# Row batches of one pair, scores led by a pair, table matmuls in idle times, and a bias on GpSimd

## The edit

`row_batches` makes every batch one pair, 16 in place of 10 per attention, and the loads of later stacks move to every second batch. In groups 1 and 2 `score_order` puts 4 units of the group's first pair ahead of the second pair's. `keep_warm` multiplies constant tables (a 128x128 identity by 512 columns, bf16) into a PSUM bank that is not in use: 14 times at the start of three norms and at the end of the rotary operands, 18 times near the end of the second attention's operands, and 3 times behind each side item that comes before the first score. The bias of the rotary projection goes from VectorE to GpSimd, one quarter behind each of the splits 4 to 7. Numbers of the ordering model change with it.

```diff
+WARM_NORM, WARM_LOADS = 14, 18
+def keep_warm(core, pe, bank, times):
+    for _ in range(times):
+        pe.matmul(bank, field(core.masks, MASKS, "ident"), core.masks[:, 0:CW], start=True, stop=True)
...
 # stage_norm: warm is 0 in the rotary attention's norm, WARM_NORM in the three others
             def _(pe):
+                keep_warm(core, pe, turned_ps[:, 0, :], warm)
                 for c in range(CHUNKS):
...
 # stage_operands, TensorE
             if rotary:
                 turn(CHUNKS - 1)
+                keep_warm(core, pe, proj_ps[:, 0, 0:2, :], WARM_NORM)
+            else:
+                pe.wait_ge(v_ready.sem, v_ready.at(CHUNKS - 1))
+                keep_warm(core, pe, v_ps[:, CHUNKS % 2, :], WARM_LOADS)
...
+WARM_SIDE = 3
+LEAD, LED = 4, 3
 def row_batches():
-    ends = [(0, 1), (1, 2)], [(PAIRS - 2, PAIRS - 1), (PAIRS - 1, PAIRS)]
-    return ends[0] + [(p, p + 2) for p in range(2, PAIRS - 2, 2)] + ends[1]
+    return [(p, p + 1) for p in range(PAIRS)]
...
-    middle = [(g, i, j) for g in range(1, GROUPS - 1) for i in range(units) for j in range(GROUP)]
-    return by_pair(0) + middle + by_pair(GROUPS - 1)
+    def led(g):
+        first, second = ([(g, i, j) for i in range(units) for j in pair] for pair in ((0, 1), (2, 3)))
+        out = first[:PAIR * LEAD]
+        for n in range(0, PAIR * units, PAIR):
+            out += second[n:n + PAIR] + first[n + PAIR * LEAD:n + PAIR * LEAD + PAIR]
+        return out
+    middle = [(g, i, j) for g in range(LED, GROUPS - 1) for i in range(units) for j in range(GROUP)]
+    return by_pair(0) + [x for g in range(1, LED) for x in led(g)] + middle + by_pair(GROUPS - 1)
...
-SPLIT_NS, ROWS_NS, PICK_NS = 3000.0, 5700.0, 1000.0
+SPLIT_NS, ROWS_NS, PICK_NS = 1300.0, 5700.0, 1000.0
...
-EARLY_PE = ((3200.0, 450.0), (4500.0, 450.0), (8500.0, 900.0), (10500.0, 900.0), (21000.0, 450.0), (22500.0, 450.0))
-EARLY_ROOT = 14000.0
+EARLY_PE = ((2800.0, 450.0), (3300.0, 450.0), (6000.0, 900.0), (7000.0, 900.0), (16000.0, 450.0), (18000.0, 450.0))
+BIAS_FROM = 4
+EARLY_ROOT = 10000.0
...
 # Early
+    def add_bias(self, pool, c):
+        xc = self.core.x[:, CHUNK * c:CHUNK * (c + 1), :]
+        pool.tensor_tensor(xc, xc, self.bo[:, None, :].to_broadcast([P, CHUNK, P]), ALU.add).then_inc(self.biased.sem, 1)
+        pool.wait_ge(self.biased.sem, self.biased.at(c + 1))
...
     def add(self, dve, banks):
-        if self.bo is not None:
-            for c in range(CHUNKS):
-                xc = x[:, CHUNK * c:CHUNK * (c + 1), :]
-                last = dve.tensor_tensor(xc, xc, self.bo[:, None, :].to_broadcast([P, CHUNK, P]), ALU.add)
-            last.then_inc(self.biased.sem, 1)
         self.copy_sums(dve, banks)
...
 # stage_attend, TensorE
-            for item in PE_ORDER:
+            first_score = min(n for n, item in enumerate(PE_ORDER) if item[0] == "score")
+            for n, item in enumerate(PE_ORDER):
...
                     side(item)
+                    if n < first_score:
+                        keep_warm(core, pe, score_slot(n), WARM_SIDE)
...
 # GpSimd
                     split_batch(item[1])
+                    if early and early.bo is not None and 0 <= item[1] - BIAS_FROM < CHUNKS:
+                        early.add_bias(pool, item[1] - BIAS_FROM)
...
 # DMA queue
                 stack_rows(b)
-                if b >= 1:
-                    load(b + 2)
+                if b >= 1 and b % PAIR:
+                    load(b // PAIR + 3)
```

More of the change, by code:

```diff
@@ L186, in stage_norm @@
 def stage_norm(core, src, eps, xT=None, token_major=None, affine=None, loads=(), meanwhile=None,
-               stats=None, begin=None):
+               stats=None, begin=None, warm=0):
     nc = core.nc
@@ L934, in __init__ @@
         self.product = core.counted("early_product_ready", HALVES)
-        self.biased = core.counted("early_bias_added", 1)
+        self.biased = core.counted("early_bias_added", CHUNKS)
         self.added = core.counted("early_added", HALVES)
@@ L987, in add @@
         x = self.core.x
-        if self.bo is not None:
-            for c in range(CHUNKS):
-                xc = x[:, CHUNK * c:CHUNK * (c + 1), :]
-                last = dve.tensor_tensor(xc, xc, self.bo[:, None, :].to_broadcast([P, CHUNK, P]), ALU.add)
-            last.then_inc(self.biased.sem, 1)
         self.copy_sums(dve, banks)
         if self.bo is not None:
-            dve.wait_ge(self.biased.sem, self.biased.at(1))
+            dve.wait_ge(self.biased.sem, self.biased.at(CHUNKS))
         for half in range(HALVES):
@@ L2909, in long_attention @@
                     stage_norm(core, x, 1e-5, xT=xT, loads=loads, begin=fixed_rows,
-                               stats=None if rotary else core.stats)
+                               stats=None if rotary else core.stats, warm=0 if rotary else WARM_NORM)
                     stage_operands(core, xT, weights, rotary, scale, stacks, v_tok)
@@ L2957, in lora @@
                 stage_norm(core, x, 1e-5, xT=xT, loads=[(weights[:, :], w_lora)], meanwhile=spread_ident,
-                           stats=core.stats)
+                           stats=core.stats, warm=WARM_NORM)
                 stage_lora_route(core, xT, weights, lowT, picksT, gate)
```

## The computation

```python
lsim = jnp.einsum('bid,bjd->bij', q_lat, lkv)
lsim = jnp.where(mask, neg, lsim)
attn = jax.nn.softmax(lsim, axis=-1)
out = jnp.einsum('bij,bjd->bid', attn, lkv)
...
return out_all @ Wo.T + bo
```

## Where the time went without the edit

| | us |
|---|---|
| time, median of 3 runs (1101.65 to 1102.01) | 1102.01 |
| the profiled execution's own time | 1099.73 |
| its span in the profile | 1098.0 |
| PE busy | 932.8 (85%) |
| DVE busy | 702.1 (64%) |
| ACT busy | 587.9 (54%) |
| POOL busy | 168.5 (15%) |

### Its profile

One profiled execution on the slowest core, in us unless ns is written; L12 is line 12 of the kernel. 1 busy time (PEld: TensorE's weight loads), 2 busy tenths in 40 slices (PEclk: granted clock), 3 DMA queues, 4 the chain that ended last, 5 costly groups with the idle time before them and its releaser, 6 DMA issues. The chain is left out here.

```text
span 1098.0 us, 18058 instructions
## 1 busy us (share of the span) xinstructions
PE 932.8 (85%) x6684; PEld 474.1 (43%) x6684; DVE 702.1 (64%) x1515; ACT 587.9 (54%) x1117; POOL 168.5 (15%) x358
## 2 busy tenths in 40 slices
PE   4416999999989999889999769975799999996898
PEld 2212333333337776446776354542333333323554
DVE  4969899998525656557465553355889999415332
ACT  1221668778866664224666423333358877882332
POOL 0130212222210022301000100003022222221000
PEclk9655799999999999899999869987599999988899
DMA  4023111110011000000000010016111110001000
GB/s 99 31 86 87 31 32 54 37 60 3 1 42 66 1 2 1 0 1 1 1 1 1 1 34 1 0 32 191 32 46 31 31 32 3 2 1 35 1 19 19
DMA packets 22426, 31.55 MB, mean 29 GB/s; under 512 B 5808, under 2 KB 14384, under 8 KB 22064
## 3 DMA queue, kind: packets, MB, share of 16 engines
q1 hardware_dynamic: 22344, 30.46, 9.6%
HBM read 22.71 MB, written 7.34 MB: 27 GB/s over the span
## 5 line engine op out<-in xcount | busy, mean ns | idle before, releaser
L1350 ACT ACTIVATE probs<-score_ps 128x512 f32<-128x512 f32 (+2 forms) x640 | 310.7, 572 | 80.5 <-PE score_ps L1204 78.2
L1277 DVE TENSOR_REDUCE negmax<-side_ps 128x2 f32<-128x1024 f32 (+3 forms) x256 | 285.7, 1170 | 24.8 <-PE side_ps L1169 23.8
L1204 PE MATMUL score_ps<-q_stack,k_stack 54*128 54x512 bf16 (+3 forms) x768 | 167.5, 346 | 7.5 <-ACT probs L1350 3.2
L1227 PE MATMUL sums_ps<-probs,v_tok 128*9 128x512 f32 (+3 forms) x1536 | 161.4, 502 | 1.2 <-ACT sums L1340 1.1
L1169 PE MATMUL side_ps<-k_stack,q_stack 54*128 54x512 bf16 (+3 forms) x768 | 141.4, 367 | 9.8 <-DVE negmax L1277 8.6
L2377 PEld LDWEIGHTS banks<-w_moe,square 128*128 128x128 f32 x768 | 101.0, 192 | 47.0 <-issue 41.7
L2426 DVE SCALAR_TENSOR_TENSOR x<-banks,share,x 128x128 f32<-128x128 f32 x256 | 71.9, 345 | 76.3 <-PE banks L2377 75.4
L1388 POOL TENSOR_SCALAR_AFFINE_SELECT probs<-probs 128x512 f32<-128x512 f32 (+1 forms) x120 | 78.3, 669 | 273.0 <-ACT probs L1350 265.8
L2377 PE MATMUL banks<-w_moe,square 128*128 128x128 f32 x768 | 102.1, 276 | 0.8 <-DVE x L2426 0.4
L2362 PE MATMUL banks<-xT_first,w_moe 128*128 128x512 f32 x192 | 100.7, 610 | 0.0
L1204 PEld LDWEIGHTS score_ps<-q_stack,k_stack 54*128 54x128 bf16 x768 | 55.0, 96 | 96.9 <-ACT probs L1350 74.2
(11 more groups left out here) (243 smaller groups left out, 1186.6 us busy)
## 6 DMA issues: line engine op xcount, KB each, us to landing
parts_rot<-parts SPq DMA_DIRECT2D x4, 768.0 KB, 3.7
parts_ali<-parts SPq DMA_DIRECT2D x4, 768.0 KB, 5.6
w_pair<-w_pair SPq DMA_DIRECT2D x1, 2561.0 KB, 10.1
w_lora<-w_lora SPq DMA_DIRECT2D x2, 906.0 KB, 4.5
w_moe<-w_moe SPq DMA_DIRECT2D x1, 1540.0 KB, 6.9
q_stack<-parts_rot SPq DMA_DIRECT2D x16, 96.0 KB
k_stack<-parts_rot SPq DMA_DIRECT2D x16, 96.0 KB
q_stack<-parts_ali SPq DMA_DIRECT2D x16, 96.0 KB
```

The costliest lines, as they stand in the source:

```text
L1204: last = pe.matmul(score_slot(m)[:, at:at + b - a], k_stack[own(s), first + kt * P:first + (kt + 1) * P], q_stack[own(s), first + a:first ...
L1227: last = pe.matmul(sums_ps[j * SLOT:j * SLOT + DH + 1, a - half * CW:b - half * CW], v_tok[:, g * GROUP + j, kt, :], probs[:, (g * N + i) ...
L1277: last = dve.tensor_reduce(negmax[:, :, pair, first:first + step * (len(segments) - 1) + 1:step], bank[:, :, 0:len(segments) * n_keys * P] ...
L1350: act.activation(probs[:, u % PROBS_RING, j, 0:w], score_slot(m)[:, 0:w], ACT.Exp).then_inc(exp_done.sem, 1)
```

## Measured

Change in run time: -0.49%.

The changed kernel takes 1095.86 us (median of 13 runs, 1090.14 to 1099.15), the kernel before 1100.70 us beside it; the ratio is 0.9951, 95% interval 0.9933 to 0.9969, so about 5 us faster.

A forecast was written before the change was run, and what follows sets the result against it. VectorE's reductions and TensorE were both taken as nearly full while the maxima run, with TensorE at low clock before that. Clock 12, batches minus 5, held-up tiles minus 2, norms plus 7 gave 12 us: 1090 us, range 1077 to 1102.

The forecast's parts named there:

- The clock: Before each attention's first scores: tables keep TensorE's clock high, opening up to 10 us; gain 6 us per attention.
- The six extra batches: Stacking of maxima in each attention: about 0.8 us per batch on VectorE, half hidden; minus 5 us in all.
- What bounds the stage: Attention while the maxima run: TensorE busy 67.56 and VectorE 66.89 of 70 us, both nearly full.
- Tables holding up tiles: Early maxima tiles: three tables at half clock take over 1 us against 1.16 us per tile; minus 2 us in all.
- strongest way to slower: Attention starts: short bursts don't raise the clock, tables hold up tiles, 12 batches cost in full; about 1110 us, slower 0.11.
- The norms: Three of four norms, where TensorE waits some 20 us: full clock speeds following transposes and projections; plus 7 us.
- The bias: Rotary projection's bias: costs VectorE 3.38 us, but VectorE later idles 4.11 us on TensorE; worth nothing.

## Review

### Why the prediction came out right, and where its reasons were wrong

The main cause of the measured gain is the stacking of maxima pair by pair (with the loads and the ordering model's price of a split that go with it), and not the table matmuls. With no tables and the old order of scores, so with the batches of one pair and the bias on GpSimd (worth nothing, see below), the kernel took 1097.49 us, a ratio of 0.9967 to the kernel before (0.9953 to 0.9980). With all tables left out the kernel took 1093.89 us, a ratio of 0.9946 (0.9931 to 0.9961), the same as the whole change (0.9951, 0.9933 to 0.9969). With the tables alone it was 1.0004 (0.9992 to 1.0017). With the old batches of up to two pairs and all else changed it was 1.0023 (1.0007 to 1.0039). The predicted 1090 us had the direction, and the range from 1077 to 1102 held the 1095.86 us. But of the 12 us forecast about 5 came, and not by the reasons given: the two gains in the sum, 12 us for the clock ahead of the scores and 7 us for the norms, were worth nothing that the runs resolve, and the gain came with the batches and their order, which the sum had as a cost and as a help to use the clock. That the time fell inside the range is to this extent luck.

- **The clock (predicted: up to 10 us of room, 6 us per attention).** This step failed. The clock did rise: 1.00 from 82.9 to 108.7 us where it had been 0.50. But the full change and the change without tables took the same time (0.9951 and 0.9946). In that stretch VectorE's reductions set the pace. Between 90 and 100 us it was busy 9.15 us at full clock and 9.31 us at half clock in the kernel without tables, and the maxima ended 193.2 and 193.1 us into the rotary attention. At 108.7 us, when scores were at last to be done beside the maxima, the clock fell to half for 13.6 us; it came back 39.4 us into the attention, against 40.4 us without any table. In the second attention it came back after 44.8 us with the tables and 44.1 without. The low clock was priced by how busy TensorE was, without asking whether it was what the stage waited for, and whether the full clock would last into the stretch where it was. The Trainium skill says in "TensorE: Matmul & The Clock Gate", section "A second HAM failure mode: psum-queue depth-cycling", that in a kernel of bf16 matmuls of 512 columns that cycles through PSUM banks, short idle times between the groups of matmuls make the clock swing between its two levels. The trace doesn't contradict that, as the longest gap in TensorE's records ahead of the fall is 1.64 us; but no run changed these gaps, so it isn't shown that they let the clock fall.
- **The six extra batches (predicted: 5 us per attention on VectorE, half of it hidden).** Right in size: without tables the maxima ended 193.1 and 188.4 us into the attentions in place of 187.8 and 185.0, 5.3 and 3.4 us later. What was missed is the return. The rows of a pair come without waiting for the second pair, TensorE does more scores meanwhile, and when the maxima of the rotary attention ended it had 76 score matmuls and 224 weighing matmuls left in place of 93 and 256. Part of that is only the later end of the maxima: 187.8 us into the attention 298 scores were done in place of 291. The rest of that attention took 47.4 us in place of 54.4, and 48.5 in place of 54.4 in the second one. Net, the attentions took 1.7 and 2.5 us less in these single profiles.
- **What bounds the stage (predicted: VectorE and TensorE both nearly full).** Right, and it decides the result: from 25 us into the attentions TensorE's busy time was 408.4 us before and 408.7 us without tables, and all of the 4.2 us by which these stretches shortened is TensorE's idle time, 23.2 down to 18.7 us.
- **Tables holding up tiles (predicted: 2 us in all).** With the tables ahead of the attentions nothing was held up, and the clock was at 1.00 from the first tile on: the first pair's maxima ended 11.5 and 11.3 us into the attentions, against 11.7 in both without tables. With those left out and the three behind each tile kept, the kernel took 1100.78 us, ratio 1.0002 (0.9992 to 1.0013): all of the gain is lost, and the first pair's maxima came about 1.4 and 1.7 us later than without any table. The predicted strongest way to slower, tables that hold up the tiles because the clock doesn't rise, had this cost in it but named the wrong condition: the clock rose, and the tables were still worth nothing.
- **The norms (predicted: 7 us).** This step failed. The three norms with tables became 0.4, 0.5 and 0.3 us shorter, 1.2 us in all. What follows did not speed up: the routing of the low-rank layer, behind two of the norms, took 14.0 and 13.2 us, against 14.0 and 11.9 before. Between 1017 and 1022 us, in the second routing, the granted clock was 0.50 in the changed kernel and 0.75 in the kernel before: with the tables it was 1.00 from 1009.8 to 1016.6 us, mostly during the norm, and 0.50 from there to 1026.9 us. The 20 us in which TensorE waited there were VectorE's time, not TensorE's. At the end of the second attention's operands the 18 tables also lasted until 759.8 us, past the 758.4 us at which the compute engines beside TensorE were done.
- **The bias (predicted: worth nothing).** Right: with the bias back on VectorE and no tables the rotary attention took 240.6 us against 240.5, ratio 0.9930 (0.9913 to 0.9947).

Three things stay open. With batches of one pair, no tables and no led order the kernel took 1097.49 us, ratio 0.9967 (0.9953 to 0.9980): how much the order adds to the batches (about 0.2%) is within the intervals. The batches were always run with the ordering model's new price of a split, and the old batches only with the old price, so the share of that number by itself isn't known. And the two attentions show 4.2 us of the 6 us that the kernel without tables gains in its profile. In that profile the first routing took 11.5 us in place of 14.0 in the kernel before, with the same code; whether this difference belongs to the change or to the single execution isn't shown.

### What to carry to other kernels

Before paying for a faster clock, find which engine the stretch waits for: matmuls that only kept TensorE busy while VectorE set the pace bought nothing here, and the full clock was gone a few us into the real work. Where two engines are both nearly full, look for the hand-over that makes one of them start late: smaller batches made VectorE end 5.3 us later in one attention and, with the new order of scores, took 7.0 us off what followed. Change one part at a time: here the batches carried more than half of the gain by themselves, and the tables carried none.

### What the runs showed of the hardware

A clock that had been 1.00 for 27 us in the rotary attention and for 31 us in the second one fell to 0.50, 3.3 and 5.9 us behind the last table. Between the last table and the fall TensorE was busy 1.52 of 3.3 us and 4.28 of 5.8 us:

```profile
105.40:108.70 3.30, 1.52 (x18) 0.76 (x16) 1.40 (x4) 2.90 (x5) 0.83 (x4) 1.00 0.00 0
782.10:787.90 5.80, 4.28 (x40) 2.02 (x40) 4.13 (x6) 5.27 (x10) 0.83 (x4) 1.00 0.01 3
```

What TensorE did in between was maxima and scores, all but one matmul on 54 or 64 of its 128 rows, with a longest gap of 1.64 us in the first case and 1.29 us in the second; why the clock fell wasn't tried. And four bias adds that took 3.38 us on VectorE before took 2.49 us when put back at another place; on GpSimd one of the four took 1.28 us.
